# Phase 1 of an attention and MLP kernel: order of the key products, engine of the weights' low half, and place of one low half in phase 2

**Trace summary.** One profiled execution on the slowest core, in us unless ns is written; L12 is line 12 of the kernel. 1 busy time (PEld: TensorE's weight loads), 2 busy tenths in 40 slices (PEclk: granted clock), 3 DMA queues, 4 the chain that ended last, 5 costly groups with the idle time before them and its releaser, 6 DMA issues.

```text
span 590.3 us, 11273 instructions
## 1 busy us (share of the span) xinstructions
PE 548.4 (93%) x3610; PEld 490.7 (83%) x3610; DVE 467.0 (79%) x1067; ACT 389.7 (66%) x636; POOL 339.7 (58%) x328
## 2 busy tenths in 40 slices
PE   7799999999998989999999999999999999999895
PEld 6678788888887879889898898988989888898785
DVE  5889999598776687878879788797887978879635
ACT  1475664456566776867768677686776867767670
POOL 3531333315132467686776867768677776777654
PEclk9799998899999999999999999999999999999999
DMA  8321221112011010110101011010110101100001
GB/s 273 120 72 46 97 71 37 36 37 72 2 37 57 0 37 1 71 41 30 72 0 71 36 37 72 0 71 36 36 71 0 71 36 36 71 0 36 37 1 74
DMA packets 11419, 29.47 MB, mean 50 GB/s; under 512 B 2048, under 2 KB 4864, under 8 KB 11392
## 3 DMA queue, kind: packets, MB, share of 16 engines
q1 hardware_dynamic: 9472, 28.32, 13.2%
q10 hardware_dynamic: 1920, 0.79, 0.6%
HBM read 20.71 MB, written 8.39 MB: 49 GB/s over the span
## 4 chain that ended last, share of the span: by engine, by line
PE 57%; DVE 23%; issue 8%; ACT 7%; POOL 3%; DMA 1%; DVEq 0%; ACTq 0%; POOLq 0%; SPq 0%
PE psum L1012 52%; PE psum L1030 4%; DVE bn_stats_b L664 4%; DVE f32r_arena L817 4%; DVE f_arena L854 3%; POOL f32r_arena L378 2%; DVE bn_stats L664 2%; ACT f_arena L486 2%; DVE mean_var L671 1%; DVE f32r_arena L703 1%; DVE n_and_ones L691 1%; ACT psum L509 1%; ACT f_arena L508 1%; DVE f_arena L710 1%; ACT f_arena L517 1%
## 5 line engine op out<-in xcount | busy, mean ns | idle before, releaser
L1012 PE MATMUL psum<-w_hi,f32r_arena 128*128 128x256 f32 x1280 | 176.2, 283 | 16.6 <-DVE f32r_arena L809 13.0
L1012 PEld LDWEIGHTS psum<-w_hi,f32r_arena 128*128 128x128 f32 x1280 | 163.5, 188 | 30.8 <-DVE f32r_arena L809 16.1
L1012 PE MATMUL psum<-f32r_arena,w_hi 128*128 128x512 f32 x512 | 141.1, 402 | 0.9 <-issue 0.9
L378 POOL TENSOR_TENSOR f32r_arena<-f_arena,f32r_arena 128x512 fp32r<-128x512 f32 x64 | 83.4, 1304 | 90.3 <-ACT f32r_arena L594 68.0
L581 ACT ACTIVATE grid_index<-psum,w_bias_in_steps 128x512 int8<-128x512 f32 x128 | 87.3, 682 | 56.4 <-PE psum L1012 56.4
L1012 PEld LDWEIGHTS psum<-f32r_arena,w_hi 128*128 128x128 f32 x512 | 88.1, 188 | 14.4 <-issue 1.1
L592 ACT ACTIVATE f_arena<-grid_index 128x512 f32<-128x512 int8 x128 | 80.9, 632 | 23.4 <-POOL f32r_arena L378 14.2
L594 ACT ACTIVATE f32r_arena<-grid_index 128x512 fp32r<-128x512 int8 x128 | 79.1, 618 | 0.0
L1012 PE MATMUL psum<-f32r_arena 128*128 128x256 f32 (+1 forms) x384 | 71.6, 336 | 2.4 <-DVE f32r_arena L703 2.4
L809 DVE TENSOR_TENSOR f32r_arena<-f_arena,f32r_arena 128x512 fp32r<-128x512 f32 x64 | 67.1, 1050 | 3.0 <-ACT f32r_arena L594 3.0
L1012 PEld LDWEIGHTS psum<-f32r_arena 128*128 128x128 f32 x384 | 59.2, 195 | 8.8 <-issue 2.6
(11 more groups left out here) (116 smaller groups left out, 917.8 us busy)
## 6 DMA issues: line engine op xcount, KB each, us to landing
f_arena<-in_L_attn_x_dram SPq DMA_DIRECT2D x32, 512.0 KB, 3.3
out_dram<-f_arena SPq DMA_DIRECT2D x15, 512.0 KB, 2.7
f_arena<-in_L_attn_w_dram SPq DMA_DIRECT2D x2, 1024.0 KB, 12.0
out_dram<-f_arena SPq DMA_DIRECT2D x2, 256.0 KB, 2.2
phi_q<-in_L_attn_wk_dram ACTq DMA_DIRECT2D x1, 256.0 KB, 4.8
phi_q<-in_L_attn_wq_dram SPq DMA_DIRECT2D x1, 256.0 KB, 5.1
phi_q<-in_L_ffn_CB_dram SPq DMA_DIRECT2D x1, 256.0 KB, 7.2
phi_q<-in_L_attn_wo_dram SPq DMA_DIRECT2D x1, 256.0 KB, 7.5
```

The source lines that it names most:

```text
L378: nc.gpsimd.tensor_tensor(t_lo[m % SLOTS], tf[m % 2], t_hi[m % SLOTS].bitcast(F32), ALU.subtract).then_inc(s["t_lo_p"], 1)
L1012: return nc.tensor.matmul(out_, lhs, rhs, start=start, stop=stop, skip_group_check=True)
```

**Old kernel.**

| | before |
|---|---|
| device time, median of 3 | 592.0 us (590.93 to 592.23) |
| profiled execution, its own time | 592.04 us |
| span in the profile | 590.3 us |
| TensorE busy | 548.4 us, 93% of the span |
| VectorE busy | 467.0 us, 79% |
| ScalarE busy | 389.7 us, 66% |
| GpSimd busy | 339.7 us, 58% |
| granted TensorE clock, 15 to 30 us | 0.72 |
| granted TensorE clock, 90 to 105 us | 0.79 |
| granted TensorE clock, 220 to 590 us | 1.00 |

**Computes.**

```python
def norm(x): return (x - mean(x)) / sqrt(var(x) + 1e-5)      # over the last axis, 256 wide

def attn_block(x):                                           # x: (2, 4096, 256) fp32
    h = norm(x) * ln1_g + ln1_b
    q, k, v = h @ wq, h @ wk, h @ wv                         # 16 heads of 16
    phi_q, phi_k = elu(q) + 1, elu(k) + 1
    kv = einsum('bshd,bshe->bhde', phi_k, v)                 # sum over the whole sequence
    z = sum(phi_k, axis=1)
    x = x + ((phi_q @ kv) / (phi_q @ z + 1e-6)) @ wo
    h = norm(x) * ln2_g + ln2_b
    return x + table_gelu(round((h @ w1) / 0.1)) @ w2        # w1: 256 x 1024, w2: 1024 x 256

def reference(x):
    x = x + attn_block(norm(x))
    return x + (norm(x) @ CB.T) * (SCB / 127) + bias
```

**Change tried.** In phase 1 TensorE does both key pairs of a block before it turns the next block's rows (block 8 keeps the old order for the turn), and ScalarE and VectorE follow that order. The weights are parted in eight slices of 576 columns in place of four of 1152: ScalarE copies the high half at the end of a block, GpSimd subtracts, in the place of VectorE, once the block after next is normalised, and ScalarE takes the size of what is left, as a sum of magnitudes, in the place of VectorE's maximum. GpSimd's subtraction for wk waits until block 0 is normalised. The flag of wo has a semaphore of its own and is taken later in block 8. In phase 2 VectorE subtracts the MLP's low half of slice 0 ahead of the statistics of the residual of the block before.

```diff
@@ -68,7 +68,7 @@
 
     W1_AT, W2_AT, CB_AT = 0, KT * FF, KT * FF + MT * D
     W2ND = CB_AT + KT * D
-    SLICES = PAIRS // 2
+    SLICES = PER_SEQ
     SLICE = W2ND // SLICES
 
     ctx = ExitStack()
...
@@ -215,9 +216,12 @@
 
             return a.rearrange("p (j d) -> p j d", j=TT)
 
-        def splits(it):
-
-            return not isinstance(it, int) or it < SLICES
+        def splits(c):
+
+            return not isinstance(c, int) or c < SLICES
+
+        def split_cols(c):
+            return bass.ds(c * SLICE, SLICE)
 
         def half_tm(a, h):
@@ -321,6 +325,7 @@
             g.sem_inc(s["xb_ready"], 2)
             power1(0, 0)
             g.wait_ge(s["wk_hi_done"], 1)
+            g.wait_ge(s["n1_ready"], 1)
             nc.gpsimd.tensor_tensor(wk_lo, wk_raw, wk_hi.bitcast(F32), ALU.subtract).then_inc(s["wk_lo_done"], 1)
             power1(1, 1)
 
@@ -412,9 +417,18 @@
                     g.wait_ge(s["xb_ready"], i + 2)
                     nc.gpsimd.tensor_tensor(xb, ot, xb, ALU.add).then_inc(s["out_ready"], 1)
 
+            def weight_rest(n, c):
+
+                g.wait_ge(s["w_hi_done"], n + 1)
+                g.wait_ge(s["n1_ready"], c + 2)
+                nc.gpsimd.tensor_tensor(w_lo[:, split_cols(n)], w_raw[:, split_cols(n)], w_hi[:, split_cols(n)].bitcast(F32),
+                                        ALU.subtract).then_inc(s["w_lo_done"], 1)
+
             def pair(it):
                 for p in range(2):
                     c = it * 2 + p
+                    if past(c, 1) and splits(c - 1):
+                        weight_rest(it * 2 + (p - 1), c)
                     if within(c + 2):
                         power1(c + 2, p)
                     if is_chunk(c, PER_SEQ):
@@ -426,7 +440,8 @@
                     if is_chunk(c, PER_SEQ + 5):
                         power(0, u2, r2, mv2, "mv2_ready", "u2_ready", "pow2")
 
-            with g.Fori(0, PER_SEQ // 2) as it:
+            pair(0)
+            with g.Fori(1, PER_SEQ // 2) as it:
                 pair(it)
             for it in range(PER_SEQ // 2, PAIRS):
                 pair(it)
@@ -516,6 +531,13 @@
             def q_relus(c):
                 act(relu_q, psum[:, QB:QB + KT, :].rearrange("p k n -> p (k n)"), ACT.Relu).then_inc(s["q_exp"], 1)
 
+            def rest_flag(n):
+
+                a.wait_ge(s["w_lo_done"], n + 1)
+                wait(a, s["w_flag"], n)
+                act(rest_size[:, :], w_lo[:, split_cols(n)].bitcast(F32), ACT.Abs,
+                    accum_out=flag_cols[:, bass.ds(n + 2, 1)]).then_inc(s["w_flag"], 1)
+
             def copy_phi(c):
 
                 wait(a, s["num_tile"], c * TT)
@@ -540,20 +562,24 @@
                         scale=lnp[:, 2 * KT + k:2 * KT + k + 1]).then_inc(s["h_hi_ready"], 1)
 
             def pair(it):
-                if splits(it):
-                    act(w_hi[:, bass.ds(it * SLICE, SLICE)], w_raw[:, bass.ds(it * SLICE, SLICE)], ACT.Copy).then_inc(s["w_hi_done"], 1)
                 for p in range(2):
                     c = it * 2 + p
                     if past(c, 1):
                         q_exps(c - 1)
                     k_pair(c, 0)
-                    if within(c + 1):
+                    if is_chunk(c, PER_SEQ):
+                        gain1(c + 1)
+                    k_pair(c, 1)
+                    if within(c + 1) and not is_chunk(c, PER_SEQ):
                         gain1(c + 1)
                     if is_chunk(c, CHUNKS - 1):
                         high_h(0)
-                    k_pair(c, 1)
                     if past(c, 1):
                         q_relus(c - 1)
+                    if splits(c):
+                        act(w_hi[:, split_cols(c)], w_raw[:, split_cols(c)], ACT.Copy).then_inc(s["w_hi_done"], 1)
+                    if past(c, 1) and splits(c - 1):
+                        rest_flag(it * 2 + (p - 1))
                     if is_chunk(c, PER_SEQ):
                         a.wait_ge(s["h_bias_turned"], 1)
                         act(h_bias[:, :], bank(TP)[:, 0:MT], ACT.Copy, scale=1.0 / STEP).then_inc(s["h_bias_ready"], 1)
@@ -852,11 +878,12 @@
                     v.wait_ge(s["xz_ready"], c + 1)
                     v.wait_ge(s["xb_ready"], i + 1)
                     ve.tensor_tensor(xp, two(BB), xz, ALU.add).then_inc(s["xp_ready"], 1)
+                if main:
+                    mlp_low(i, 0)
+                if prv:
                     v.wait_ge(s["xp_ready"], c + 1)
                     sums(xp, bn_b, "bn3")
                     mean_var(i - 1, bn_b, mv3, "bn3", "mv3_ready")
-                if main:
-                    mlp_low(i, 0)
                 if is_chunk(i, 0):
                     attend(1, 1)
                     mlp_low(i, 1)
@@ -903,32 +930,14 @@
                     if within(c + 2):
                         stats1(c + 2, p, it + 1)
                     phi_key(c, 0)
-                    if p == 0 and splits(it):
-                        cols = slice(it * SLICE, it * SLICE + SLICE) if isinstance(it, int) else bass.ds(it * SLICE, SLICE)
-                        v.wait_ge(s["w_hi_done"], it + 1)
-                        ve.tensor_tensor(w_lo[:, cols], w_raw[:, cols], w_hi[:, cols].bitcast(F32),
-                                         ALU.subtract).then_inc(s["w_lo_done"], 1)
-                    if p == 1 and splits(it):
-                        cols = slice(it * SLICE, it * SLICE + SLICE) if isinstance(it, int) else bass.ds(it * SLICE, SLICE)
-                        at = slice(it + 2, it + 3) if isinstance(it, int) else bass.ds(it + 2, 1)
-                        v.wait_ge(s["w_lo_done"], it + 1)
-                        ve.tensor_reduce(flag_cols[:, at], w_lo[:, cols].bitcast(F32),
-                                         AX.X, ALU.max, apply_absolute_value=True).then_inc(s["w_flag"], 1)
-                    if within(c + 1):
-                        high1(c + 1, 1 - p)
                     phi_key(c, 1)
                     if is_chunk(c, PER_SEQ + 1):
                         flag_value(PP, 2, "flag2")
+                    if within(c + 1):
+                        high1(c + 1, 1 - p)
+                        low1(c + 1, 1 - p)
                     if past(c, 1):
                         phi_query(c - 1)
-                    if within(c + 1):
-                        low1(c + 1, 1 - p)
-                    if is_chunk(c, PER_SEQ):
-                        v.wait_ge(s["wo_lo_done"], KT)
-                        ve.tensor_reduce(flag_cols[:, 2 + SLICES:3 + SLICES], wo_lo[:, :].bitcast(F32), AX.X, ALU.max,
-                                         apply_absolute_value=True).then_inc(s["w_flag"], 1)
-                        v.wait_ge(s["w_flag"], SLICES + 1)
-                        flag_column(2, SLICES + 1, 4 + SLICES)
                     if is_chunk(c, PER_SEQ + 1):
                         turned_sums(0, TP)
                     if is_chunk(c, PER_SEQ + 2):
@@ -939,6 +948,13 @@
                         attn_low(0)
                     if within(c + 2):
                         norm1(c + 2, p)
+                    if is_chunk(c, PER_SEQ):
+                        v.wait_ge(s["wo_lo_done"], KT)
+                        ve.tensor_reduce(flag_cols[:, 2 + SLICES:3 + SLICES], wo_lo[:, :].bitcast(F32), AX.X, ALU.max,
+                                         apply_absolute_value=True).then_inc(s["wo_flag"], 1)
+                        v.wait_ge(s["wo_flag"], 1)
+                        v.wait_ge(s["w_flag"], SLICES)
+                        flag_column(2, SLICES + 1, 4 + SLICES)
                     if is_chunk(c, PER_SEQ + 5):
                         first_residual(0)
                     if is_chunk(c, PER_SEQ + 6):
@@ -1121,14 +1137,16 @@
                     for p in range(2):
                         c = it * 2 + p
                         key_pair(c, p, 0)
-                        if within(c + 1):
+                        if is_chunk(c, PER_SEQ):
                             turn1(c + 1, 1 - p)
-                        if is_chunk(c, CHUNKS - 1):
-                            turn2(0)
                         key_pair(c, p, 1)
                         if is_chunk(c, PER_SEQ):
                             pe.wait_ge(s["a1_ready"], c + 2)
                             project_bias(TP)
+                        elif within(c + 1):
+                            turn1(c + 1, 1 - p)
+                        if is_chunk(c, CHUNKS - 1):
+                            turn2(0)
                         gather(c, p, 0)
 
                         if is_chunk(c, PER_SEQ + 1):
```

More of the change, by code:

```diff
@@ L125, in build @@
         k8 = sb("grid_index", [P, 2, CHUNK], I8)
+        rest_size = sb("weights_rest_size", [P, SLICE])
         h_bias = sb("w1_bias_in_steps", [P, MT])
@@ L192, in build @@
             wk_lo_done tables_ready w2_half xb_half xp_half bn_half mv_half u_half pow_half n_half turned_half s_hi_half s_lo_half cb_half ot_half out_half
```

(2 more changed lines are left out.)

**After the run.** The kernel now needs 2.8% less time.

The changed kernel takes 575.4 us, the median of four runs (573.73 to 575.67), against 591.5 us before (four runs, 590.93 to 592.23). The ratio is 0.972, 95% interval 0.970 to 0.974: about 16 us less. The profiled execution is the fastest of the four, 573.73 us, with a span of 571.9 us, 18.4 us under the span of before (590.3 us); that one was itself profiled in an execution of 592.04 us, near the upper end of its runs, so the two traces lie further apart than the medians.

What follows compares the result with a forecast made beforehand. VectorE and TensorE together were taken to hold the first eight blocks, TensorE the later ones, and VectorE's chain to the attention product phase 2; 592.0 - 6.4 - 1 - 5 gave about 580 us, range 573 to 589.

Steps and rivals of the forecast that it cites:

- the 0.85 us wait of TensorE: Phase 2, before the first down product: TensorE waits 0.85 us for a low half of 1.22 us; not all of it gainable.
- 0.35 us a block in phase 2, 5 us in all: Phase 2, 14 blocks: gain from moving the low half ahead of the statistics, 0.54 us less some delay to GpSimd's power.
- the 0.54 us of stretching: Phase 2: VectorE's low half takes 1.22 us where the same subtraction takes 0.68 us elsewhere; only this excess can be gained.
- some delay of GpSimd's power: Phase 2: GpSimd's power was expected to come somewhat later, lowering the 0.54 us gain to 0.35 us a block.
- 0.8 us a block in the first eight blocks, 6.4 us: Phase 1, first eight blocks of 9.2 us: gain from taking 1.35 us off VectorE and ending the second gather's wait.
- The second gather's wait of 0.47 us: Phase 1, TensorE: wait for keys in each block, expected to go as the second key pair reaches ScalarE ahead of the gain.
- the maximum of the forecast: Phase 1: ScalarE, with time to spare, was to take over VectorE's maximum for the weights' low half.
- The forecast's 7.9 us of work on VectorE: Phase 1, first eight blocks: VectorE was to keep about 7.9 us of work a block after the change.
- 1 us in the later blocks: Phase 1 after the first eight blocks: TensorE holds these blocks, so they gain perhaps 1 us in all.
- The strongest way to end slower: Phase 2: GpSimd's sum starts first, low half waits nearly 2.40 us, 14 blocks slide about 1.9 us, 611 us; slower 0.13.

**Why the prediction was right, and which of its terms were mis-sized.**

The forecast was about 580 us, range 573 to 589, against 592.0 us; measured were 575.4 us against 591.5 us. Direction and both places of the gain were right, the sizes in both were not, and the errors partly cancel: the first eight blocks gave less than forecast, phase 2 nearly twice as much.

- **Main cause: GpSimd's sum no longer holds up the low half in phase 2.** The forecast read that VectorE's low half, a subtraction of two operands in SBUF, ended 0.55 us after GpSimd's sum as if it had to wait for it, and said that moved ahead of the statistics it would start before that sum. Both are shown. This one move, made alone in the kernel before, took it from 590.3 to 581.2 us. The low half fell from 1.22 to 0.68 us (from 1.12 to 1.22 us before in all blocks, 0.68 us after in all); with it 0.46 us later, behind one of the four statistics, it took 2.72 us, ended 0.55 us after the sum, and the kernel took 623.0 us. The Trainium skill, page "SBUF — State Buffer", section "Who interferes with whom", says that a VectorE instruction with two SBUF inputs contends with a GpSimd instruction that reads SBUF, that this contention is an exclusive lock, and that the order of issue decides which of the two blocks. The trace agrees: 0.68 us one way, 2.72 us the other, and GpSimd's sum at 2.71 in place of 2.40 us when it starts second, while the last 0.44 us of the low half run.
- **Not the 0.85 us wait of TensorE.** The forecast said that this wait would only move to the attention product, which needs statistics, low half and attention's low half in either order. It did: the down product's waits fell from 13.0 to 1.4 us and the attention product's rose from 2.8 to 8.8 us. Who had counted the wait that vanished would have said 12 us. What counts is VectorE's chain up to the attention product, which became 0.65 us shorter in the mean, 9.1 us over 14 blocks; 9.8 us came, and the rest was not traced.
- **Mis-sized: 0.35 us a block in phase 2, 5 us in all.** It was 0.70 us a block between the first and last MLP residual, 9.8 us. With the phase 2 part alone the kernel took 581.2 against 590.3 us. Two steps failed. The forecast held that no more than the 0.54 us of stretching could be gained, and it took some delay of GpSimd's power off that: no delay came. The power ended at 376.50 us, 5.48 us after the MLP residual, and before 5.49 us after it, because its first step takes 0.20 us now and took 0.52 us before, when it began at 388.04 us and ended at 388.56 us, just behind the low half (388.51 us); that makes up for the sum's later end. On top of the 0.54 us lie 0.15 us, and 0.12 us of them are a pause that was filled: the low half starts 0.08 us before the MLP residual ends, while before the change the statistics, which read that residual, began 0.04 us after its end. The pause of 0.15 us between the statistics and their means stays. With GpSimd's sum begun later and VectorE's order as before, the attention product also came 0.56 us earlier: that much is the contention alone. As a whole that kernel took 610.3 us, because the sum then held up the normalising.
- **Mis-sized: 0.8 us a block in the first eight blocks, 6.4 us.** It was 0.51 us a block in blocks 1 to 7 and 1.0 us up to block 0's queries, 4.6 us. The second gather's wait of 0.47 us went as said (ScalarE takes a sum of magnitudes there, not the maximum of the forecast, and nothing in the sum hangs on it), but TensorE waits 0.25 to 0.44 us ahead of the first gather now. What the forecast left out is that with both key pairs first ScalarE's gain comes later, and VectorE waits 0.7 us a block for it. The forecast's 7.9 us of work on VectorE were 9.2 less 1.35, which still held pauses: in blocks 1 to 7 VectorE was busy 8.59 of 9.19 us before and 7.47 of 8.68 us after, so VectorE's work is no longer the limit. TensorE was busy 8.62 us of a block before and 8.37 us after; a block of 8.4 us, as the forecast's 0.8 us asks for, would have left it no pause at all. The new order alone gave 8.93 us a block, the parting on GpSimd alone 9.03 us, both 8.68 us. Which wait sets the 8.68 us was not tested further.
- **Not in the forecast: block 8.** It fell from 17.62 to 14.32 us in the profiled pair. There TensorE runs 32 products of one column, and during them or just behind them its granted clock falls to 0.50, which is its 1.2 GHz level: before from 100 to 108 us, after only in the window from 98 to 100 us, with partial windows on either side. The length of the block goes with the length of that stretch, in eight profiles of seven kernels: about 10 us at half clock with 17.62 us, 7 us with 15.95 to 16.04 us, 3 us with 14.32 us. As executions with the same phase 1 had 17.62 and 15.96 us, not all of it can be put down to the change. For the forecast this was luck, as it stands in none of its steps; with it phase 1 came to 8.2 us between the two traces, without it to 4.9 us, where the forecast had 7.4 us.
- **About right: 1 us in the later blocks.** Between the two traces blocks 9 to 15 gave 0.36 us, with block 9 0.85 us longer behind the short block 8. In profiles with an equal block 8 (15.95 to 15.97 us) they took 68.50 us with the changed phase 1, against 69.62 and 69.83 us with the old one.
- **The other side.** The strongest way to end slower was that GpSimd's sum starts first, 1.9 us more a block and 611 us in all. The margin was 0.24 us in the block read (372.17 against 372.41) and never under 0.16 us. With the low half behind one of the four statistics the sum did start first: the block took 1.5 us more than before the change where the clock stayed up, one statistic being done by then, and the kernel 623.0 us. The mechanism was real; what the price lacked is the about 15 us of slower products, as TensorE's clock fell to half in eight of the blocks with the longer waits.

**What to carry to other kernels.**

When an instruction of VectorE takes longer in one place of a block than in another, look at what GpSimd does in that moment, and whether the instruction ends by a constant after GpSimd's; here 0.55 us each time. Then choose what lies beside the long GpSimd operation: the statistics, which kept their 1.40 us here, and not a subtraction of two SBUF operands or the normalising. And taking work off the fullest engine pays only as far as its next input comes earlier too: 1.35 us a block taken off VectorE shortened the block by 0.16 us alone, and by 0.25 us (8.93 to 8.68 us) once the order was changed as well.

**What the runs showed of the hardware that was not expected.**

The normalising (one SBUF operand and two scalars, fp32, 128x256) also stands still behind GpSimd's sum: one of its four pieces took up to 2.51 us in place of 0.41 us when the sum was laid beside it, while the statistics kept 1.40 us with the sum beside them, in the changed kernel. The Trainium skill, page "SBUF — State Buffer", section "Who interferes with whom", counts tensor_scalar among the operations that can take the pair of ports shared with GpSimd when their operands meet the conditions. The 2.51 us agree with that.

In block 8 TensorE's clock fell to half while its records show it busy. The windows view of the changed kernel:

```profile
94.00:96.00 2.00, 2.00 (x20) 2.00 (x20) 1.85 (x9) 1.13 (x3) 0.39 (x3) 1.00 0.00 0
96.00:98.00 2.00, 2.00 (x9) 1.69 (x9) 1.97 (x3) 0.18 (x1) 2.00 (x2) 0.66 0.03 8
98.00:100.00 2.00, 2.00 (x6) 1.55 (x5) 1.89 (x4) 0.00 (x0) 2.00 (x2) 0.50 0.01 4
100.00:102.00 2.00, 2.00 (x11) 1.73 (x10) 0.36 (x1) 0.00 (x0) 1.82 (x4) 0.99 0.00 0
```

It had waited 0.71 us and then run the 32 one-column products from 92.61 to 96.34 us; which of what it did there makes the clock fall was not tested. The length of block 8 took the values 14.32, 15.95 to 16.04 and 17.62 us in eight profiles, steps of about 1.65 us, and each value had its own mean clock between 88 and 112 us: 0.93, 0.86 and 0.79.

In long waits of phase 2 the clock fell as well. With the low half behind one statistic TensorE waited 0.8 and 1.7 us in each block, and its clock was at half for part of eight of 14 blocks: these took 27.5 to 29.1 us (the last one 26.7 us), the others 26.2 to 26.3 us. In the changed kernel, whose attention product waits 0.64 us, it stayed at 1.00 throughout phase 2.
